# Cross attentions of a 12-block model: shared bank for the last transposes of two units, and the 16-wide softmax divided before the transposes

## The diff under test

In all three stages the transposes are done a pair of units at a time: each unit has a bank of its own for the first two key chunks, and then the four transposes of the last chunk of both units go into one bank, copied out by one ScalarE instruction into a tile `probsT_tail` that the two units share. A pair thus claims three banks for its transposes, where it claimed four. In the 16-wide stage the exponentials also accumulate their sums on ScalarE, VectorE takes the reciprocals (100x2), GpSimd multiplies the probabilities ahead of the transposes, and the matmuls against ones, the 128x100 reciprocal and the multiplication of the heads' output are gone; a copy takes the place of the latter.

```diff
@@ -1511,7 +1511,8 @@
         parts = s.ring("context_hi_lo", 2, [P, 2, DC, S2 + 1], F32R)
         q, kT = s.ring("qT", QRING, [P, 2, GC], F32R), s.ring("kT", KRING, [P, 2, S2 + 1], F32R)
         v = s.ring("values", 2, [P, KC, FEAT])
-        probs, pT = s.ring("probs", 4, [P, 2, S2]), s.ring("probsT", 2, [P, KC, 2, T])
+        probs, pT = s.ring("probs", 4, [P, 2, S2]), s.ring("probsT", 2, [P, KC - 1, 2, T])
+        pT_tail = s.sb("probsT_tail", [P, 2, 2, T])
         small, oT = s.ring("softmax_small", 5, [P, 4, 2]), s.ring("heads_outT", 2, [P, FC, T])
         if masked:
             mask, hide = s.ring("mask", 2, [P, S2], U8), s.ring("hide", 3, [P, S2])
...
@@ -1632,22 +1633,28 @@
                 ins.then_inc(slot.full, 1)
 
             def transposes(n):
-                for half, kcs in enumerate((range(KC - 1), range(KC - 1, KC))):
-                    bank = one.claim(pe, ("pT", n, half))
-                    if half == 0:
-                        pe.wait_ge(*normalised.at(n + 1))
-                    for j, kc in enumerate(kcs):
-                        k0, kn = KEY_CHUNKS[kc]
+
+                for unit in (n, n + 1):
+                    bank = one.claim(pe, ("pT", unit, 0))
+                    pe.wait_ge(*normalised.at(unit + 1))
+                    for kc, (k0, kn) in enumerate(KEY_CHUNKS[:KC - 1]):
                         for i in range(2):
-                            ins = pe.transpose(bank.t[0:kn, (2 * j + i) * T:(2 * j + i + 1) * T],
-                                               probs[n % 4][0:T, i, k0:k0 + kn], k.ident[0:T, 0:T])
+                            ins = pe.transpose(bank.t[0:kn, (2 * kc + i) * T:(2 * kc + i + 1) * T],
+                                               probs[unit % 4][0:T, i, k0:k0 + kn], k.ident[0:T, 0:T])
                     ins.then_inc(bank.full, 1)
+                bank, (k0, kn) = one.claim(pe, ("pT", n, 1)), KEY_CHUNKS[KC - 1]
+                for unit in (n, n + 1):
+                    for i in range(2):
+                        at = (2 * (unit - n) + i) * T
+                        ins = pe.transpose(bank.t[0:kn, at:at + T], probs[unit % 4][0:T, i, k0:k0 + kn],
+                                           k.ident[0:T, 0:T])
+                ins.then_inc(bank.full, 1)
 
             def heads(n):
                 b, u = n // UNITS, n % UNITS
                 bank = one.claim(pe, ("heads", n))
-                for half in range(2):
-                    pe.wait_ge(*one.emptied(("pT", n, half)))
+                pe.wait_ge(*one.emptied(("pT", n, 0)))
+                pe.wait_ge(*one.emptied(("pT", n // 2 * 2, 1)))
                 if u == 0:
                     for i in range(len(PIECES)):
                         pe.wait_ge(*one.emptied(("v", b, i)))
@@ -1655,7 +1662,7 @@
                     for i in range(2):
                         ins = pe.matmul(bank.t[i * HD:(i + 1) * HD, 0:T],
                                         v[b % 2][0:kn, kc, (2 * u + i) * HD:(2 * u + i + 1) * HD],
-                                        pT[n % 2][0:kn, kc, i, :], start=(kc == 0), stop=(kc == KC - 1))
+                                        pT[n % 2][0:kn, kc, i, :] if kc < KC - 1 else pT_tail[0:kn, n % 2, i, :], start=(kc == 0), stop=(kc == KC - 1))
                 ins.then_inc(bank.full, 1)
 
             def out(b):
...
@@ -1739,7 +1745,7 @@
                     source, done = two.tile(("scores", n))[0:T, :, 0:S2], two.free(("scores", n))
                     act.wait_ge(*max_done.at(n + 1))
                     if n >= 4:
-                        act.wait_ge(*one.full(("pT", n - 4, 1)))
+                        act.wait_ge(*one.full(("pT", n // 2 * 2 - 4, 1)))
                 for i in range(2):
                     ins = act.activation(p[0:T, i, :], source[:, i, :], ACT.Exp, bias=sm[0:T, 1, i:i + 1],
                                          scale=-1.0 if masked else 1.0, accum_out=sm[0:T, 2, i:i + 1])
@@ -1749,8 +1755,8 @@
                 key, kn = ("pT", n, 1), KEY_CHUNKS[KC - 1][1]
                 act.wait_ge(*one.full(key))
                 if n >= 2:
-                    act.wait_ge(*one.full(("heads", n - 2)))
-                act.activation(pT[n % 2][0:kn, KC - 1], one.tile(key)[0:kn, 0:2 * T].rearrange("p (i t) -> p i t", t=T),
+                    act.wait_ge(*one.full(("heads", n - 1)))
+                act.activation(pT_tail[0:kn], one.tile(key)[0:kn, 0:4 * T].rearrange("p (u i t) -> p u i t", i=2, t=T),
                                ACT.Copy).then_inc(one.free(key), 1)
 
             def weight(i, lo):
...
@@ -1850,7 +1855,7 @@
                     dve.wait_ge(*one.full(("heads", n - 2)))
                 key, kn = ("pT", n, 0), KEY_CHUNKS[0][1]
                 dve.wait_ge(*one.full(key))
-                dve.tensor_copy(pT[n % 2][0:kn, 0:KC - 1], one.tile(key)[0:kn, 0:2 * (KC - 1) * T]
+                dve.tensor_copy(pT[n % 2][0:kn], one.tile(key)[0:kn, 0:2 * (KC - 1) * T]
                                 .rearrange("p (c i t) -> p c i t", i=2, t=T)).then_inc(one.free(key), 1)
 
             def heads(n):
...
-        probs, pT = s.ring("probs", 4, [P, 2, S2]), s.ring("probsT", TRING, [P, KC, 2, T])
-        top, ones = s.ring("neg_max", 4, [P, 2]), s.sb("ones_by_parity", [P, 2, STRIP])
-        oT, inverse = s.ring("heads_outT", 2, [P, DC, T]), s.ring("inverse_sums", 2, [P, T])
+        probs, pT = s.ring("probs", 4, [P, 2, S2]), s.ring("probsT", TRING, [P, KC - 1, 2, T])
+        pT_tail = s.ring("probsT_tail", TRING // 2, [P, 2, 2, T])
+        top, sums = s.ring("neg_max", 4, [P, 2]), s.ring("sums", 4, [P, 2, 2])
+        oT = s.ring("heads_outT", 2, [P, DC, T])
         whole_loaded, ctx_loaded = [s.loaded() for _ in "kv"], s.loaded()
...
+
+        def probsT(n, kc, i):
+
+            kn = KEY_CHUNKS[kc][1]
+            return pT[n % TRING][0:kn, kc, i, :] if kc < KC - 1 else pT_tail[n // 2 % (TRING // 2)][0:kn, n % 2, i, :]
...
@@ -2035,36 +2046,40 @@
                 ins.then_inc(slot.full, 1)
 
             def transposes(n):
-                for half, kcs in enumerate((range(KC - 1), range(KC - 1, KC))):
-                    bank = one.claim(pe, ("pT", n, half))
-                    if half == 0:
-                        pe.wait_ge(*two.emptied(("scores", n)))
-                    for j, kc in enumerate(kcs):
-                        k0, kn = KEY_CHUNKS[kc]
+
+                for unit in (n, n + 1):
+                    bank = one.claim(pe, ("pT", unit, 0))
+                    pe.wait_ge(*normalised.at(unit + 1))
+                    for kc, (k0, kn) in enumerate(KEY_CHUNKS[:KC - 1]):
                         for i in range(2):
-                            ins = pe.transpose(bank.t[0:kn, (2 * j + i) * T:(2 * j + i + 1) * T],
-                                               probs[n % 4][0:T, i, k0:k0 + kn], k.ident[0:T, 0:T])
+                            ins = pe.transpose(bank.t[0:kn, (2 * kc + i) * T:(2 * kc + i + 1) * T],
+                                               probs[unit % 4][0:T, i, k0:k0 + kn], k.ident[0:T, 0:T])
                     ins.then_inc(bank.full, 1)
+                bank, (k0, kn) = one.claim(pe, ("pT", n, 1)), KEY_CHUNKS[KC - 1]
+                for unit in (n, n + 1):
+                    for i in range(2):
+                        at = (2 * (unit - n) + i) * T
+                        ins = pe.transpose(bank.t[0:kn, at:at + T], probs[unit % 4][0:T, i, k0:k0 + kn],
+                                           k.ident[0:T, 0:T])
+                ins.then_inc(bank.full, 1)
 
             def heads(chunk):
                 b, c, last = chunk // DC, chunk % DC, chunk * CUNITS + CUNITS - 1
                 bank = one.claim(pe, ("heads", chunk))
-                for half in range(2):
-                    pe.wait_ge(*one.emptied(("pT", last, half)))
+                pe.wait_ge(*one.emptied(("pT", last, 0)))
+                pe.wait_ge(*one.emptied(("pT", last - 1, 1)))
                 if c == 0:
                     pe.wait_ge(*v_zeroed.at(2))
-                    pe.wait_ge(*ones_set.at(3))
                     for kc in range(KC):
                         pe.wait_ge(*one.emptied(("v", b, kc)))
-                for col, weight in ((0, lambda kn, kc, j, e: v[b % 2][0:kn, kc, 4 * c + j, e * STRIP:(e + 1) * STRIP]),
-                                    (P, lambda kn, kc, j, e: ones[0:kn, e, :])):
-                    for e in range(2):
-                        for kc, (k0, kn) in enumerate(KEY_CHUNKS):
-                            for j in range(P // STRIP):
-                                n = chunk * CUNITS + e * 2 + j // 2
-                                ins = pe.matmul(bank.t[j * STRIP:(j + 1) * STRIP, col:col + T], weight(kn, kc, j, e),
-                                                pT[n % TRING][0:kn, kc, j % 2, :], start=(e == 0 and kc == 0),
-                                                stop=(e == 1 and kc == KC - 1))
+                for e in range(2):
```

(61 more changed lines are left out.)

## The computation

```python
def _L2_xattn_ref(q, k, v, Wq, bq, Wk, bk, Wv, bv, Wo, bo):      # 16 heads of 16
    qh = (q @ Wq.T + bq).reshape(bs, -1, H, DK).transpose(0, 2, 1, 3)
    kh = (k @ Wk.T + bk).reshape(bs, -1, H, DK).transpose(0, 2, 1, 3)
    vh = (v @ Wv.T + bv).reshape(bs, -1, H, DK).transpose(0, 2, 1, 3)
    scores = jnp.einsum('bhqd,bhkd->bhqk', qh, kh) / math.sqrt(DK)
    attn = jax.nn.softmax(scores, axis=-1)
    out = jnp.einsum('bhqk,bhkd->bhqd', attn, vh)
    return out.transpose(0, 2, 1, 3).reshape(B, S, D) @ Wo.T + bo
# _L1_xattn_ref and _L3_xattn_ref: the same with 16 heads of 64 (1024 features), L1 with a mask on the keys
x = x + _L1_xattn_ref(_layernorm(x), ctx_1024, ctx_1024, mask, ...)
...
x = x + _L2_xattn_ref(_layernorm(x), ctx_1024, ctx_1024, ...)
...
x = x + _L3_xattn_ref(_layernorm(x), ctx_1024, ...)
```

## Where the time went without the edit

| | |
|---|---|
| time, median of three runs | 3759.86 us |
| profiled execution: its own time, its span | 3768.56 us, 3767.2 us |
| busy over the whole span | PE 81%, VectorE 54%, ScalarE 36%, GpSimd 17% |
| 64-wide, masked, 870 to 1455 us (585 us) | PE 569.91 us busy, granted clock 1.00 |
| 64-wide, last, 3095 to 3685 us (590 us) | PE 570.59 us busy, granted clock 1.00 |
| 16-wide, 1856 to 2252 us (396 us) | PE 326.04, VectorE 275.44, ScalarE 188.44, GpSimd 3.02 us busy, granted clock 0.88 |

### Profiler output for the unedited kernel

One profiled execution on the slowest core, in us unless ns is written; L12 is line 12 of the kernel. 1 busy time (PEld: TensorE's weight loads), 2 busy tenths in 40 slices (PEclk: granted clock), 3 DMA queues, 4 the chain that ended last, 5 costly groups with the idle time before them and its releaser, 6 DMA issues.

```text
span 3767.2 us, 68081 instructions
## 1 busy us (share of the span) xinstructions
PE 3038.3 (81%) x27044; PEld 2403.4 (64%) x27044; DVE 2029.3 (54%) x4871; ACT 1355.0 (36%) x3145; POOL 656.8 (17%) x512
## 2 busy tenths in 40 slices
PE   5998595869999997588788876835864879999996
PEld 3666484557888885455566664635862558888884
DVE  4567403556666667523567664552435655555554
ACT  1122132224454545211344442213531235455552
POOL 1333202002232232000000000042003002323232
PEclk9999697989999998788888897957986989999998
DMA  3000481010000000100100000032311010000000
GB/s 95 9 20 28 162 269 50 2 62 14 10 14 10 14 6 24 40 0 0 35 14 18 14 6 12 2 102 78 117 41 42 2 58 13 9 13 9 9 5 26
DMA packets 94296, 136.95 MB, mean 36 GB/s; under 512 B 15042, under 2 KB 72331, under 8 KB 93857
## 3 DMA queue, kind: packets, MB, share of 16 engines
q1 hardware_dynamic: 87840, 124.65, 10.3%
q0 software_dynamic: 6144, 7.96, 0.7%
HBM read 116.44 MB, written 18.02 MB: 36 GB/s over the span
## 4 chain that ended last, share of the span: by engine, by line
PE 60%; issue 13%; DVE 13%; ACT 5%; POOL 4%; DMA 3%; POOLq 1%; SPq 1%; ACTq 0%; DVEq 0%
PE bank L395 40%; PE bank L1656 4%; PE scores L1630 3%; PE scores L1230 3%; PE bank L1642 2%; PE bank L2065 2%; DVE neg_max L1283 1%; PE scores L1219 1%; PE bank L1259 1%; DVE o L645 1%; POOL L_expert_in L919 1%; POOL o L680 1%; PE scores L2033 1%; POOL gathered L938 1%; POOL gn_small L676 1%
## 5 line engine op out<-in xcount | busy, mean ns | idle before, releaser
L1918 POOL TENSOR_TENSOR probs<-probs,softmax_small 100x722 f32<-100x722 f32 x256 | 353.3, 1401 | 872.7 <-DVE softmax_small L1846 872.7
L395 PE MATMUL bank<-context_hi_lo,Wk_hi 128*128 128x362 f32 x1152 | 317.7, 357 | 16.9 <-DVE context_hi_lo L1782 13.2
L395 PE MATMUL bank<-Wv_hi,context_hi_lo 128*128 128x512 f32 (+3 forms) x960 | 317.0, 379 | 9.9 <-DVE context_hi_lo L2162 9.9
L253 POOL TENSOR_TENSOR rstd<-rstd,minus_half 100x4 f32<-100x4 f32 x56 | 58.1, 1038 | 1301.5 <-DVE rstd L235 1301.1
L395 PEld LDWEIGHTS bank<-context_hi_lo,Wk_hi 128*128 128x128 f32 x1152 | 202.9, 191 | 56.6 <-issue 17.0
L395 PEld LDWEIGHTS bank<-Wv_hi,context_hi_lo 128*128 128x128 f32 (+1 forms) x960 | 172.1, 184 | 46.6 <-issue 16.2
L395 PE MATMUL bank<-context_hi_lo,Wk_lo 128*128 128x362 f32 x576 | 190.5, 331 | 0.0
L1642 PE MATMUL bank<-ident,probs 100*128 100x100 f32 (+1 forms) x1536 | 171.7, 256 | 23.1 <-DVE kT L1805 12.7
L1744 ACT ACTIVATE probs<-probs,softmax_small 100x361 f32<-100x361 f32 x256 | 150.0, 589 | 108.9 <-DVE softmax_small L1835 108.9
L323 PE MATMUL bank<-ident,xn 100*128 100x100 f32 x384 | 57.8, 310 | 161.9 <-ACT xn L260 95.3
L1642 PEld LDWEIGHTS bank<-ident,probs 100*128 100x128 f32 (+1 forms) x1536 | 157.2, 151 | 47.1 <-DVE kT L1805 16.1
(11 more groups left out here) (391 smaller groups left out, 7212.4 us busy)
## 6 DMA issues: line engine op xcount, KB each, us to landing
w<-in_L_ffn_W SPq DMA_DIRECT2D x32, 1024.0 KB, 10.3
contextT<-in_ctxT SPq DMA_DIRECT2D x64, 361.0 KB, 2.9
w<-in_L_ffn_moe_w SPq DMA_DIRECT2D x16, 1024.0 KB, 9.5
L_expert_in<-zero SPq DMA_DIRECT2D x8, 500.0 KB
expert_in<-L_expert_in SPq DMA_DIRECT2D x8, 500.0 KB
L_expert_out<-expert_out SPq DMA_DIRECT2D x8, 500.0 KB
values<-in_L_xattn_Wk SPq DMA_DIRECT2D x2, 1024.0 KB
L_xattn_Wq<-in_L_xattn_Wq SPq DMA_DIRECT2D x2, 1024.0 KB
```

The source lines that it names most:

```text
L395: ins = pe.matmul(out, lhsT, rhs, start=(i == 0), stop=(i == len(pairs) - 1))
L1918: pool.tensor_tensor(p, p, inv.unsqueeze(2).broadcast_to([T, 2, S2]), ALU.mult).then_inc(normalised.tick(), 1)
```

## Measured

Faster: a run takes 1.1% less time than it did.

The whole change took 3723.24 us, the median of six runs (3716.77 to 3728.81), against 3758.91 us for the kernel before beside it (3755.06 to 3766.3): a ratio of 0.9891, with a 95% interval of 0.9874 to 0.9908. That is 36 us by the medians. The forecast was 3710 us, a gain of 50 us, with a range of 3682 to 3738: the direction was right and the time lies in the range, but the gain was put too high, and its parts were further off than their sum.

What follows compares the result with a forecast made beforehand. No engine full in the 16-wide stage, PE stalling on banks and VectorE; 64-wide stages nearly pure PE time. Net about 42 us plus 8 us sum to 50 us: 3759.9 - 50 = 3710 us, range 3682 to 3738.

Steps and rivals of the forecast that it cites:

- the bank in the 64-wide stages: 64-wide stages: the same bank change takes back at most the waits for keys inside 23.1 us of PE idle; 8 us counted.
- The bank in the 16-wide stage: 16-wide stage: of 42.6 us PE waited for the keys' copy, most returns as heads waiting for probsT; a third, 14 us, gained.
- The ones matmuls: 16-wide stage: removing them, 1.25 us per chunk at full clock, 32 times, takes 40 us off PE's path.
- the way to the other side: 16-wide stage: granted clock falls below 0.88 and GpSimd's product comes 0.8 us x 64 too late; 3775 us, chance of slower 0.04.
- The moved division: 16-wide stage: added accumulator reads charged 20 us, GpSimd's product mostly hidden, against some 8 us gained from the removed reciprocal.
- the reciprocal: 16-wide stage: removing the 783 ns reciprocal, behind which a bank is sometimes held, gains some 8 us.
- a read: 16-wide stage: accumulator read of about 0.20 us after each exponential, four per pair; 32 x 0.8 = 26 us, partly hidden, 20 charged.
- GpSimd's product: 16-wide stage: 1401 ns, runs an iteration ahead of its transposes and mostly hides.

## Review

### Why the direction was right and the parts were not

The main cause of the measured gain is a wait for a PSUM bank that went from the 64-wide stages. The single banks are a ring of four, and the transposes of a pair of units took four claims. In the one pair per batch that makes keys and no values, PE stood ahead of the last transposes until VectorE had copied the keys out of the bank that the fourth claim came round to. With three claims a pair this is gone: with the change in the two 64-wide stages alone the kernel took 3737.04 us, a ratio of 0.9925 to the kernel before, and these stages took 577.9 and 579.5 us instead of 592.2 and 592.3. Passing over one bank of the ring, with the shared bank, copy and tile left as they are, made the stages 26.2 and 22.8 us longer than with the change. So 27 of the 48 us by which the three stages got shorter are this wait's. The rest is the 16-wide stage, 404.7 to 383.6 us.

That the time came out inside the range is in part luck: the forecast had 8 us for the bank in the 64-wide stages, where 27 us came, and 14 and 40 us for the bank and the ones in the 16-wide stage, where 2.8 and 28.5 us came. Errors of +19, -11 and -11.5 us nearly cancel in the sum.

**The bank in the 64-wide stages, 8 us in the forecast, 27 us measured.** This step failed by its size. The prediction had the right mechanism, took "at most the waits for keys inside 23.1 us of PE idle" as a bound, and then counted a third of it without a reason. The bound was too low as well, since 27 us came. Little else can hold PE in these stages: it was busy 570 of 585 us at a clock of 1.00. So the wait that was taken away came back in full, and with some more: in one pair of the last stage the time from the start of the transposes to the next scores went from 2.12 to 1.15 us, by 0.97 us, where the timeline of the kernel before had 0.72 us as idle. Most of the rest is overlap: a transpose is about 0.25 us long, but where nothing is waited for the next one starts 0.09 us after it, so idle time that is counted from its end leaves 0.17 us out.

**The bank in the 16-wide stage, 14 us in the forecast, 2.8 us measured.** The step said that two thirds of PE's wait ahead of the last transposes would return as a wait of the heads for `probsT`. Nearly all of it did. With the shared bank alone in that stage it took 402.4 us against 405.2; the last transposes' wait fell from 45.0 to 6.7 us, the heads' wait rose from 11.0 to 49.7 us. The bank was not what the pair was waiting for. VectorE copies `probsT` after the keys, and the keys come after the exponentials; PE arrived earlier at the same chain.

**The ones matmuls, 40 us in the forecast, 28.5 us measured.** Here the prediction multiplied one stretch at full clock, 1.25 us, by 32. In the kernel before the 32 stretches add up to 50.8 us (1.59 us on average, up to 2.26), since many of them ran at the lower clock. And they did not come back in full: with the ones put back into the whole change the stage took 412.1 us instead of 383.6, 28.5 us for 56.7 us of matmuls. The other part went to the clock: PE's busy time fell by 24.6 us only, and the mean of the values' matmuls is 344 ns without the ones and 309 with them, that of the queries' 723 and 553 ns, that of the transposes 286 and 257 ns. For the most part this is not a lower clock but other work in the slow stretches. The ones stood behind the heads' wait, where the clock is low; without them the transposes and the keys' and values' matmuls stand there, with 61 us at 1.2 GHz where they had 11 us. The time at 1.2 GHz grew only from 112 to 125 us.

**The fall of the clock, in the forecast only as the way to the other side.** The mean clock of the 16-wide stage fell from 0.88 to 0.84; what this fall alone cost was not measured, but what the low clock costs in the changed kernel was. The heads' wait, 53.4 us in 30 waits, stands in nearly every chunk of four units, and the mean of 0.84 is a mix of time at 1.2 and at 2.4 GHz: each of the 23 slow stretches of the stage starts in a wait of PE or within 2 us behind one. Matmuls of no use, put into this wait, raised the mean to 0.96, and the stage fell from 383.6 to 352.7 us, the kernel to 3687.56 us. So at least 31 us of that stage were the price of the low clock. PE's idle time in the stage fell from 70 to 36 us, and no wait, copy or order of the other work was changed. By the Trainium skill, page "TensorE: Matmul & The Clock Gate", section "What's actually happening", the default state is throttled and activity releases the throttle. The runs agree in the direction: without the ones the clock was lower, 0.84 for 0.86, and with more work in the wait it was higher, 0.96. The Trainium skill, page "TensorE: Matmul & The Clock Gate", section "A second HAM failure mode: psum-queue depth-cycling", tells of a kernel in which short idle times between groups of matmuls make the clock swing. The trace agrees: with waits of 1.8 us on average the clock changed 45 times in the 383.6 us of the stage.

**The moved division, a loss of 20 us less 8 for the reciprocal in the forecast, a loss of 9.7 us measured.** This step held. With the ones in both kernels and the shared bank in both, dividing ahead of the transposes took 412.1 us and dividing behind the heads 402.4, at clocks of 0.86 and 0.87. Without any division the stage took 365.3 us, 18.3 us less than with the whole change. The detail was off, though. These are the groups of the whole change, 1846 to 2222 us:

```profile
L2294 POOL TENSOR_TENSOR probs<-probs,sums 100x722 f32<-100x722 f32 x124 | 170.2, 1390 | 202.5 <-DVE sums L2224 202.4
...
L2145 ACT ACTIVATION_READ_ACCUMULATOR probs<-scores,neg_max 100x1 f32 x244 | 49.5, 203 | 0.0
...
L2224 DVE RECIPROCAL sums<-sums 100x2 f32<-100x2 f32 x123 | 19.1, 156 | 1.6 <-ACT probs L2145 1.6
```

A read is 203 ns long, but it overlaps its exponential: the timeline has the next exponential starting 0.54 us after the last with the read, 0.45 us without, so a read costs ScalarE about 0.09 us and a pair 0.35 us, not 0.8. GpSimd's product did not hide entirely: the transposes waited 8.3 us for it, far from the 64 x 0.8 = 51 us that the forecast named for its way to a loss. How the 18.3 us divide between reads, reciprocals and products was not tried.

In the 16-wide stage the terms are -2.8 us for the bank, +9.7 for the division and -28.5 for the ones. They are steps of one row of kernels, 405.2, 402.4, 412.1 and 383.6 us, so that they add up to -21.6 us is no check of them; taken in another order the terms could differ.

What stays open: the stage lengths of the two profiles add up to 48 us, the medians differ by 36 us, and the ratio gives 41 us, with an interval of 35 to 47. Part of this is the reference: the kernel before took 3758.91 us in the six runs beside the change and 3767.47 us, the median of nineteen, beside the experiments, which would make it 44 us. The kernel's other parts, which no edit touched, differ by several us from one execution to the next (the stretch between the 16-wide and the last 64-wide stage took between 835 and 845 us in the runs here), and the profiled execution of the kernel before was 9.7 us above its median. I take the stage lengths for the parts and the ratio for the whole.

### What to carry to other kernels

A wait that is removed is worth its whole length where the engine has hardly another wait (PE busy 97% here), and next to nothing where the same chain ends a step later (2.8 us here); ask for each such row what the engine would wait for next, and price it by that. Before work is taken off TensorE in a stage with regular waits, look at the granted clock of the stage and at what stands in its slow stretches: in this one half of the 57 us of removed matmuls was lost again, as other work moved into the slow stretches, and a short burst of matmuls inside the wait was worth 31 us. A ring of banks can be made cheaper by claiming once less in each turn, without a bank more.

### What the runs showed of the hardware

- Adding 46 us of matmuls that nothing reads made the stage 30.9 us shorter, when they stood in PE's waits; the granted clock went from 0.84 to 0.96 of full speed.
- With waits of 1.8 us on average, one in nearly each chunk of some 12 us, the mean clock was 0.84 while PE was busy 313 of 383 us.
- Matmuls right behind such a wait ran slow: of 112 us at 1.2 GHz, 74 fell on the heads' matmuls and the ones. When the ones were removed, the slow time stayed (125 us) and fell on the work that came next.
- The read of the accumulator after an exponential is 0.20 us long and delays the next exponential by about 0.09 us.
